# A gated cross-attention and expert kernel: one load placed earlier, and the last batch's way from its attention to its router written another way

## The chip, the cores and the metric

The kernel runs on one core of one Trainium2 chip. The metric is the time of one execution on the device in microseconds (us). PE is the engine of matrix products (TensorE), DVE is VectorE, ACT is ScalarE, POOL is GpSimd, and SP is the engine that issues most DMAs.

## The reference

`x` has 4 batches of 512 tokens of 256 channels. Attention has 16 heads of 16 channels and 1024 keys, 512 of them from the context. Then each token goes to its two best of 8 experts, each of which takes 256 tokens of each rank at most (`capacity`), in the order of the tokens.

```python
def attention(x, ctx):                       # x is layernormed
    q, k, v = heads(x @ w_qkv.T)
    k, v = concat(ctx_k, k), concat(ctx_v, v)
    return softmax(q * 16 ** -0.5 @ k.T) @ v @ w_proj.T + b_proj
x = x + tanh(g_xattn) * attention(layernorm(x), ctx)
xf = layernorm(x)
scores = softmax(xf @ router_w)
weights, experts = top_k(scores, 2)
for k in range(2):                           # capacity = tokens / 8, the rest is dropped
    y = dispatch(xf, experts[:, k])          # gelu(xe @ w1[e]) @ w2[e], scattered back
    out += y * weights[:, k]
x = x + tanh(g_ffn) * (out + bias)
```

## The kernel before, in words

**Attention** runs in 16 groups: 4 batches of 4 groups of 4 heads. A group is 16 steps, so there are 256 steps, `c` = 0 to 255. In a step PE makes two 128x512 score products (L1478), two products for the row maximum of a unit that is due 26 steps later (L1337, `LEAD`), and half of a product of exponentials and values (eight records of L1498). DVE takes a maximum over 1024 scores per step (L1069), ACT two exponentials (L903). `steps_at(c)` lists by hand what else belongs to a step; each engine runs through the same list and takes its own part, in that order. Semaphores tie the engines together, and each engine waits in the order of its own queue.

The queries and keys of a group come from DRAM in 12 DMAs (`load_group`, L425), issued by SP. They overwrite what the group four before had. Group `g+3` is loaded in group `g`: at its step 12 where `g % 4 == 1`, otherwise at step 1. The row maxima of group 4 (batch 1's first) are due from step 64 - 26 = 38 on, and PE waits there for its load. SP's list around it also has the fills of the expert slots (`slot_rows<-empty`, L392), the context of batch 3 (`ctxk<-ctx_kT` at step 20, L364, which POOL cuts in two at step 24 and SP stores at step 25) and the rows of shifts at step 7 of each group (L402). POOL makes the shifts (`neg_parts`), and PE needs them at the next group's first step.

**The last batch** can't hide its routing behind attention. From the last exponential on, a chain leads through all engines: attention output turned (`last_t1`), projected onto four banks (`last_proj1`, L1563), `x` added by DVE (L1143), moments (L1008), variance and Newton steps (L1015 to L1031), rows normalised by ACT and DVE (L942, L1036), turned (L1572), router logits (L1582, L1588), softmax over 8 experts (L1189 to L1196), the two best (L1202, L1207), the one-hot `hot` (L1211), ranks by PE (L1601), slots and `lays` (L1251), then PE places the rows of expert 0 with `lays` (L1633) and begins with the experts (L1659, L1671). Beside it, ACT and POOL cut expert 0's first weights in two (`w_hi` L825, `w_lo` L676, two pieces of 128x1024 by POOL), POOL makes `xd_lo` (L697) and scatters the rows (L681), and `keep_busy` (L1377) gives PE products that nobody reads.

## Time and profile before

| | us |
|---|---|
| median of 3 runs | 684.89 |
| lowest, highest | 678.75, 684.95 |
| the profiled execution | 681.63 |
| its span, first to last instruction | 679.9 |
| mean granted clock of PE | 0.984 of full |
| PE busy | 648.7 (95%) |
| DVE, ACT, POOL busy | 475.2, 441.7, 271.9 |

Outside the span lie 1.7 us. PE's busy share counts products that only keep it busy, and the time in which its clock is halved.

### The profile page before, as it was taken

The numbers are of one execution on the slowest core, as the hardware profiler recorded it, in microseconds if no ns is written. First come the engines' busy times: TensorE is split into PE (matmuls) and PEld (weight loads), VectorE is DVE, ScalarE is ACT, GpSimd is POOL, SyncE is SP. The second block draws the span as 40 slices with busy tenths as digits, with TensorE's granted clock in tenths as the row PEclk, the third lists the DMA queues.
The fourth block names the chain that finished last, engine by engine and source line by source line (L and its number), as shares of the span: only waits on it lengthen the run. The fifth ranks groups of instructions, "written<-read, shape, count | busy, mean of one in ns | idle before, by whom it ended". The sixth has DMA issues, their size and how long they took to land.

```text
span 679.9 us, 13044 instructions
## 1 busy us (share of the span) xinstructions
PE 648.7 (95%) x4976; PEld 379.8 (56%) x4976; DVE 475.2 (70%) x719; ACT 441.7 (65%) x789; POOL 271.9 (40%) x347
## 2 busy tenths in 40 slices
PE   8989997999999999999999999997999999999993
PEld 6536333343434334435333433436799899889983
DVE  7878997889568998667999699216656544644550
ACT  2413886788677888667888788764546644754550
POOL 6063344110254470245360220065765366447533
PEclk9989998899999999999999999999999999999997
DMA  7699629654107854005985000024175545535012
GB/s 253 217 182 189 207 80 196 136 106 71 32 1 191 145 127 70 3 1 166 146 242 72 2 2 2 1 93 155 43 245 155 143 95 140 170 95 143 9 18 31
DMA packets 49280, 74.42 MB, mean 109 GB/s; under 512 B 6796, under 2 KB 32501, under 8 KB 49224
## 3 DMA queue, kind: packets, MB, share of 16 engines
q1 hardware_dynamic: 42504, 64.05, 38.9%
q0 software_dynamic: 6720, 9.61, 7.1%
q8 instruction: 37, 0.61, 0.4%
q14 instruction: 19, 0.16, 0.1%
HBM read 46.86 MB, written 27.36 MB: 109 GB/s over the span
## 4 chain that ended last, share of the span: by engine, by line
PE 83%; DVE 7%; ACT 3%; issue 2%; DMA 2%; POOL 1%; SPq 1%; POOLq 0%; DVEq 0%
PE ps L1478 21%; PE ps L1498 19%; PE ps L1659 13%; PE ps L1671 12%; PE ps L1386 3%; PE ps L1337 2%; PE ps L1392 2%; DVE mx L1069 2%; PE ps L1541 2%; ACT pexp L903 2%; PE ps L1508 1%; ACT o_t L909 1%; PE ps L1532 1%; DVE stats L1008 1%; POOL out L787 1%
## 5 line engine op out<-in xcount | busy, mean ns | idle before, releaser
L1069 DVE TENSOR_REDUCE mx<-ps 128x1 f32<-128x1024 f32 x256 | 311.8, 1224 | 61.1 <-PE ps L1337 59.7
L903 ACT ACTIVATE pexp<-ps 128x512 f32<-128x512 f32 x512 | 277.9, 598 | 54.5 <-PE ps L1478 46.6
L1337 PE MATMUL ps<-k,q 48*128 48x512 f32 x512 | 187.0, 449 | 6.7 <-DMA k<-k_parts 3.4
L1478 PE MATMUL ps<-q,k 50*128 50x512 f32 x512 | 190.1, 449 | 0.5 <-DVE o_natT L1179 0.4
L1498 PE MATMUL ps<-pexp,v_ones 128*32 128x256 f32 x2048 | 165.1, 395 | 4.6 <-ACT o_t L909 4.1
L1478 PEld LDWEIGHTS ps<-q,k 50*128 50x128 f32 x512 | 78.1, 186 | 96.3 <-ACT pexp L903 54.6
L1498 PEld LDWEIGHTS ps<-pexp,v_ones 128*32 128x32 f32 x2048 | 41.0, 108 | 96.7 <-issue 72.6
L1337 PEld LDWEIGHTS ps<-k,q 48*128 48x128 f32 x512 | 77.0, 186 | 16.5 <-DVE mx L1069 7.1
L969 ACT ACTIVATE hid<-ps 128x512 f32<-128x512 f32 x64 | 38.4, 600 | 66.7 <-PE ps L1659 60.2
L552 POOL TENSOR_TENSOR neg_parts<-neg_m,held_p 16x128 fp32r<-16x128 f32 x16 | 6.2, 389 | 176.2 <-ACT neg_m L817 176.2
L1671 PE MATMUL ps<-w_hi,hid_hi 128*128 128x256 f32 x256 | 72.7, 284 | 0.0
L1290 DVE TENSOR_TENSOR hid_lo<-hid,hid_hi 128x512 fp32r<-128x512 f32 x64 | 46.2, 726 | 37.4 <-ACT hid_hi L971 37.4
L1671 PE MATMUL ps<-w_lo,hid_hi 128*128 128x256 f32 x256 | 71.9, 281 | 0.0
L1671 PE MATMUL ps<-w_hi,hid_lo 128*128 128x256 f32 x256 | 71.9, 281 | 0.0
L540 POOL TENSOR_TENSOR held_p<-held_p 128x1 f32<-128x1 f32 x67 | 28.5, 426 | 68.7 <-ACT x1T L817 31.4
L676 POOL TENSOR_TENSOR w_lo<-w_raw,w_hi 128x1024 fp32r<-128x1024 f32 x16 | 38.3, 2411 | 42.9 <-ACT w_hi L825 38.6
L787 POOL DMA_INDIRECT out<-y_sb,tok_u x32 | 49.9, 1558 | 9.2 <-issue 9.2
L1283 DVE TENSOR_SCALAR y_sb<-ps,xe 128x256 f32<-128x256 f32 x32 | 15.4, 482 | 50.8 <-PE ps L1671 50.8
L1659 PE MATMUL ps<-xeT_hi,w_hi 128*128 128x512 f32 x128 | 50.4, 394 | 0.0
L1659 PE MATMUL ps<-xeT_lo,w_hi 128*128 128x512 f32 x128 | 50.3, 393 | 0.0
L1659 PE MATMUL ps<-xeT_hi,w_lo 128*128 128x512 f32 x128 | 50.2, 392 | 0.0
L1671 PEld LDWEIGHTS ps<-w_hi,hid_hi 128*128 128x128 f32 x256 | 48.6, 190 | 0.4 <-DVE w_lo L1257 0.4
(172 smaller groups left out, 823.0 us busy)
## 6 DMA issues: line engine op xcount, KB each, us to landing
w_raw<-w SPq DMA_DIRECT2D x16, 1024.0 KB, 7.4
k<-k_parts SPq DMA_DIRECT2D x90, 128.0 KB, 4.9
q<-q_parts SPq DMA_DIRECT2D x90, 64.0 KB, 4.6
xe<-slot_rows SPq DMA_DIRECT2D x9, 518.0 KB, 4.5
slot_rows<-empty SPq DMA_DIRECT2D x16, 259.0 KB, 4.3
ctxk<-ctx_kT SPq DMA_DIRECT2D x4, 512.0 KB, 6.8
v_stash<-ctx_v SPq DMA_DIRECT2D x4, 512.0 KB, 7.7
k_parts<-ctx_hi SPq DMA_DIRECT2D x4, 512.0 KB, 3.5
```

What stands on the lines that cost most here:

```text
L540: return pool.tensor_tensor(held_p[:, k:k + 1], held_p[:, 9:10], held_p[:, 9:10], ALU.mult)
L676: pool.tensor_tensor(lo, raw, hi, ALU.subtract).then_inc(w1_lo, 1)
L787: pool.indirect_dma_start(out=out, out_offset=bass.IndirectOffsetOnAxis(ap=tok_u[k][:, s:s + 1], axis=0), in_=y_sb[k][:, s, :], in_offset= ...
L903: act.activation(buf[:, 2 * pair + j, :], scores_bank(st.n), ACT.Exp).then_inc(exp_done, 1)
L969: act.activation(hid[:, f % 4, :], bank(2 + f % 4), ACT.Gelu_apprx_tanh).then_inc(h_out, 1)
L1069: dve.reduce_max(mx[:, u // SLOTS_PER_GROUP % 2, at:at + 1], bank(2 * (u % 2), 2).rearrange("p a t -> p (a t)"), AX_X).then_inc(max_done, 1)
L1290: dve.tensor_tensor(hid_p[1][:, f, :], hid[:, f % 4, :], hid_p[0][:, f, :], ALU.subtract) \
L1337: mm = pe.matmul(bank(2 * (u % 2) + at), q6[rows, col, qt * P:(qt + 1) * P], k6[rows, col, at * 512:(at + 1) * 512], start=True, stop=True)
L1478: pe.matmul(scores_bank(st.n), k6[rows, col, kt * P:(kt + 1) * P], q6[rows, col, :], start=True, stop=True).then_inc(st_ready, 1)
L1498: mm = pe.matmul(bank(6)[hh * 2 * D:(hh + 1) * 2 * D, at], v_ones[:, n, g % G * HG + hh, :], pexp[n % NP][:, slot, at], start=(n == 0 and ...
L1659: mm = pe.matmul(bank(2 + f % 4), w1_p[k][a][:, c, f * P:(f + 1) * P], xeT[b][:, c, :], start=(c, a, b) == terms[0], stop=(c, a, b) == ter ...
L1671: mm = pe.matmul(bank(6 + s % 2)[:, 0:C], hid_p[a][:, f, s * P:(s + 1) * P], w2_p[k][b][:, f, :], start=(f, a, b) == terms[0], stop=(f, a, ...
```

## The change

- The load of group 4 is issued at step 17 (group 1, step 1) and no longer at step 28. Loads of the groups 8 and 12 stay.
- Last batch: PE adds `x` to the projection as a product with the identity (`add_x`). For that `w_p` is scaled by `tanh_g` once, by POOL, behind batch 2's projection. DVE takes the moments from the banks. ACT copies the sums to `x_sb`.
- Rows of the last batch are turned one by one as they come. `keep_busy` does 16, 0 and 5 products where it did 26, 4 and 6.
- In all batches the two best are found on the logits. The softmax comes behind that, over 8 shifted logits and the two best, and its weights behind the ranks. In the last batch the scatters now wait for them (`xd_done`).
- POOL cuts the first piece of expert 0's w1 where it did both, the second after DVE's two normalised rows.

```diff
-    if behind and s == (12 if g % G == 1 else 1) and g + 3 < NGROUP:
+    if behind and s == (12 if g in (G + 1, 2 * G + 1) else 1) and g + 3 < NGROUP:
         yield "load", g + 3
...
-                 9: ["last_x1_t"], 10: ["router", "router_t", "softmax", "top2", "expert_of", "ranks", "scatter0", "scatter1",
+                 9: ["last_x1_t"], 10: ["router", "router_t", "top2", "expert_of", "softmax", "ranks", "gates", "scatter0", "scatter1",
                       "residual"]}
...
-                            cut_w1(0, 0)
+                            cut_w1(0, 0, (0,))
                         if what == "router" and n == B - 1:
+                            pool.wait_ge(rows_by[1], 2)
+                            cut_w1(0, 0, (1,))
                             pool.wait_ge(xd_cut, 1)
...
+                            if n == B - 2 and half == 1:
+                                pool.tensor_scalar(w_p[:, :, :], w_p[:, :, :], tanh_g[:, 0:1], None, ALU.mult) \
+                                    .then_inc(wp_scaled, 1)
...
+                            for j in range(2):
+                                act.wait_ge(x1_read, j + 1)
+                                act.activation(x_sb[:, n * QT + 2 * j:n * QT + 2 * j + 2, :],
+                                               bank(2 - 2 * j, 2)[:, :, 0:C], ACT.Copy).then_inc(x1_kept, 1)
...
-                                rows = x_sb[:, n * QT + 2 * j:n * QT + 2 * j + 2, :]
                                 dve.wait_ge(last_ready, j + 1)
-                                link(dve.scalar_tensor_tensor(out=rows, in0=bank(2 - 2 * j, 2)[:, :, 0:C], scalar=tanh_g[:, 0:1], in1=rows,
-                                                              op0=ALU.mult, op1=ALU.add))
-                                hold()
-                                ins = moments(range(2 * j, 2 * j + 2), lambda t: x_row(n, t))
-                            link(ins)
+                                moments(range(2 * j, 2 * j + 2), lambda t: bank((2 + t) % QT)[:, 0:C]).then_inc(x1_read, 1)
+                            dve.wait_ge(x1_read, 2)
...
+                            if what == "last_proj1":
+                                add_x(n, (0, 1))
+                                pe.wait_ge(misc_free, turn.at())
...
+                            if what == "last_proj_3":
+                                add_x(n, (2, 3))
                         elif what == "last_x1_t":
-                            keep_busy(26, bank(6))
-                            pe.wait_ge(x1_done, rt.at(1))
-                            for k in range(2):
-                                for q in range(QT):
+                            keep_busy(16, bank(6))
+                            for q, by, count in ((2, 1, 1), (3, 1, 2), (0, 0, 1), (1, 0, 2)):
+                                pe.wait_ge(rows_by[by], count)
+                                for k in range(2):
...
+            def add_x(b, tiles):
+
+                pe.wait_ge(xb_done, B)
+                for t in tiles:
+                    pe.matmul(bank((2 + t) % QT)[:, 0:C], ident[:, :], x_sb[:, b * QT + t, :], start=False, stop=False)
```

SP around step 17, before: after the fills of steps 12 to 15 come the context load of batch 3, the shifts of group 2, the context's stores, fills, and then the load of group 4 (its first rows).

```order
L392 DMA slot_rows<-empty 128x2x259 x4
L364 DMA ctxk<-ctx_kT 128x2x512
L402 DMA q<-neg_parts 1x8x128 x4
L371 DMA k_parts<-ctx_hi 128x2x512
L371 DMA k_parts<-ctxk 128x2x512
L392 DMA slot_rows<-empty 128x2x259 x2
L425 DMA q<-q_parts 16x2x512
L425 DMA k<-k_parts 16x2x1024
```

The same place in the changed kernel (line numbers are 3 higher).

```order
L405 DMA q<-neg_parts 1x8x128 x4
L374 DMA k_parts<-ctx_hi 128x2x512
L374 DMA k_parts<-ctxk 128x2x512
L395 DMA slot_rows<-empty 128x2x259 x4
L428 DMA q<-q_parts 16x2x512
L428 DMA k<-k_parts 16x2x1024
```

SP in the changed kernel again, from the last of the load's twelve DMAs on.

```order
L428 DMA k<-k_parts 16x2x1024
L367 DMA ctxk<-ctx_kT 128x2x512
L405 DMA q<-neg_parts 1x8x128 x4
L374 DMA k_parts<-ctx_hi 128x2x512
L374 DMA k_parts<-ctxk 128x2x512
L395 DMA slot_rows<-empty 128x2x259 x4
```

The load stands directly behind the four fills: its twelve DMAs moved ahead of the context load, of the shifts of group 2 and of two stores.

DVE in the last batch, before, from `x` being added to the first Newton step.

```order
L1143 SCALAR_TENSOR_TENSOR x_sb<-ps,tanh_g,x_sb 128x512
L999 COPY held<-held 128x1
L1008 BN_STATS stats<-x_sb 128x6 x2
L1143 SCALAR_TENSOR_TENSOR x_sb<-ps,tanh_g,x_sb 128x512
L999 COPY held<-held 128x1
L1008 BN_STATS stats<-x_sb 128x6 x2
L999 COPY held<-held 128x1
L1015 BN_AGGR meanvar<-stats 128x2 x4
L1018 TENSOR_SCALAR var<-meanvar 128x4
L1019 TENSOR_SCALAR rstd<-var 128x4
L1028 SCALAR_TENSOR_TENSOR root_t<-rstd 128x4
```

DVE at the same place now.

```order
L1023 BN_STATS stats<-ps 128x6 x4
L1014 COPY held<-held 128x1
L1030 BN_AGGR meanvar<-stats 128x2 x4
L1033 TENSOR_SCALAR var<-meanvar 128x4
L1034 TENSOR_SCALAR rstd<-var 128x4
L1043 SCALAR_TENSOR_TENSOR root_t<-rstd 128x4
```

Two additions and two holds are gone, and the moments read `ps`, the banks.

DVE behind the router, before, from the maximum of the logits to `hot`.

```order
L1189 TENSOR_REDUCE lmax<-ps 128x4
L1190 TENSOR_TENSOR lshift<-ps,lmax 128x32
L1194 TENSOR_REDUCE lsum<-lexp 128x4
L1195 RECIPROCAL lsum<-lsum 128x4
L1196 TENSOR_TENSOR score<-lexp,lsum 128x32
L999 COPY held<-held 128x1
L1202 MAX top<-score 128x8 x4
L999 COPY held<-held 128x1
L1207 MAX_INDEX top_e<-top,score 128x8 x4
L1209 CAST top_ef<-top_e 128x8
L1211 TENSOR_TENSOR hot<-iota_e,top_ef 128x4x8 x2
```

Now:

```order
L1201 COPY logits<-ps 128x32
L1207 MAX top<-logits 128x8 x4
L1224 MAX_INDEX top_e<-top,logits 128x8 x4
L1226 CAST top_ef<-top_e 128x8
L1228 TENSOR_TENSOR hot<-iota_e,top_ef 128x4x8 x2
L1233 SCALAR_TENSOR_TENSOR base<-top_ef,slot_base 128x8
L1235 TENSOR_TENSOR lshift<-logits,top 128x4x8
L1237 TENSOR_TENSOR lshift<-top 128x4x2
```

The softmax left this place; its sum, reciprocal and product stand behind the last `lays`, ahead of `xeT_lo`.

PE at the end of attention, before.

```order
L1563 MATMUL ps<-w_p,o_natT 128x256
L1508 MATMUL ps<-ident,o_t 128x128 x4
L1563 MATMUL ps<-w_p,o_natT 128x256
L1551 MATMUL ps<-ident,o_nat 128x128 x4
L1563 MATMUL ps<-w_p,o_natT 128x256 x4
L1377 MATMUL ps<-ident 128x128 x26
L1572 MATMUL ps<-ident,xd_last 128x128 x8
```

Now:

```order
L1583 MATMUL ps<-w_p,o_natT 128x256
L1524 MATMUL ps<-ident,o_t 128x128 x4
L1583 MATMUL ps<-w_p,o_natT 128x256
L1643 MATMUL ps<-x_sb,ident 128x256 x2
L1567 MATMUL ps<-ident,o_nat 128x128 x4
L1643 MATMUL ps<-x_sb,ident 128x256 x2
L1583 MATMUL ps<-w_p,o_natT 128x256 x4
L1393 MATMUL ps<-ident 128x128 x16
L1594 MATMUL ps<-ident,xd_last 128x128 x8
```

Two products of `x_sb` stand ahead of the turn of `o_nat`, and two ahead of the last projection.

## Rows read from the trace of the kernel before

**Rows 1.** Timeline of PE, 84 to 136 us: start, us, line, operation [idle before <-releaser]

```profile
85.61 0.49 PE L1478 MATMUL ps<-q,k 50*128 50x512 f32 x1
...
106.42 0.49 PE L1478 MATMUL ps<-q,k 50*128 50x512 f32 x1
...
112.24 0.50 PE L1478 MATMUL ps<-q,k 50*128 50x512 f32 x1
116.14 0.79 PE L1337 MATMUL ps<-k,q 48*128 48x512 f32 x1 [3.40 <-DMA k<-k_parts]
...
134.94 0.49 PE L1478 MATMUL ps<-q,k 50*128 50x512 f32 x1
```

**Rows 2.** Windows: us, busy time of each engine (records), PEclk, DMA share, GB/s

```profile
45.00:50.00 5.00, 4.00 (x6) 1.46 (x6) 3.12 (x3) 0.05 (x1) 0.00 (x0) 0.66 1.07 149
115.00:125.00 10.00, 8.86 (x48) 2.88 (x48) 4.45 (x4) 4.12 (x8) 1.98 (x4) 0.50 1.01 163
```

**Rows 3.** Timeline of SP's issues, 80 to 118 us

```profile
84.17 0.53 SPq L364 DMA_DIRECT2D ctxk<-ctx_kT  x1
...
103.18 0.66 SPq L425 DMA_DIRECT2D q<-q_parts  x1
```

**Rows 4.** Page, part 6: issues, KB each, median us to landing

```profile
ctxk<-ctx_kT SPq DMA_DIRECT2D x4, 512.0 KB, 6.8
```

**Rows 5.** Timeline of POOL, 90 to 125 us

```profile
95.56 1.88 POOL L552 TENSOR_TENSOR ctx_hi<-ctxk,held_p 128x1024 fp32r<-128x1024 f32 x1
...
121.35 0.39 POOL L552 TENSOR_TENSOR neg_parts<-neg_m,held_p 16x128 fp32r<-16x128 f32 x1 [12.32 <-ACT neg_m L817]
```

**Rows 6.** Timeline of all engines, 457 to 480 us, last batch

```profile
458.79 0.66 PE L1551 MATMUL ps<-ident,o_nat 128*128 128x128 f32 x4 [0.38 <-DVE o_nat L1133]
...
460.13 1.99 PE L1563 MATMUL ps<-w_p,o_natT 128*128 128x256 f32 x8 [0.69 <-ACT o_natT L817]
...
461.11 4.71 POOL L676 TENSOR_TENSOR w_lo<-w_raw,w_hi 128x1024 fp32r<-128x1024 f32 x2 [0.20 <-ACT w_hi L825]
461.39 0.75 DVE L1143 SCALAR_TENSOR_TENSOR x_sb<-ps,tanh_g,x_sb 128x512 f32<-128x512 f32 x1 [2.65 <-PE ps L1563]
...
463.74 0.74 DVE L1008 BATCH_NORM_STATS2 stats<-x_sb 128x6 f32<-128x256 f32 x2
464.52 0.15 DVE L999 COPY held<-held 128x1 f32<-128x1 f32 x1
...
465.00 0.85 DVE L1018 TENSOR_SCALAR var<-meanvar 128x4 f32<-128x4 f32 x1
...
468.05 1.09 ACT L942 ACTIVATE xd_last<-x_sb,shift,rstd 128x256 f32<-128x256 f32 x2 [4.18 <-DVE shift L1172]
...
470.33 0.69 DVE L1150 COPY x1T<-ps 128x512 f32<-128x512 f32 x1 [1.66 <-PE ps L1572]
...
472.56 0.19 DVE L1189 TENSOR_REDUCE lmax<-ps 128x4 f32<-128x32 f32 x1 [1.55 <-PE ps L1588]
...
474.01 0.36 DVE L1202 MAX8 top<-score 128x8 f32<-128x8 f32 x4
...
474.40 0.15 DVE L999 COPY held<-held 128x1 f32<-128x1 f32 x1
...
475.35 0.29 DVE L1211 TENSOR_TENSOR hot<-iota_e,top_ef 128x32 bf16<-128x32 f32 x2
...
478.00 1.66 DVE L1251 TENSOR_SCALAR lays<-slot_no,base 128x256 fp32r<-128x256 f32 x6
```

**Rows 7.** Line L1018 alone: duration ns min/median/max, first and last start

```profile
L1018 DVE TENSOR_SCALAR var<-meanvar x7: 170/172/850, 7.0 to 465.0; 128x4 f32<-128x4 f32 x6, 128x8 f32<-128x8 f32 x1
```

**Rows 8.** Timeline of POOL, 470 to 508 us

```profile
471.51 2.17 POOL L697 TENSOR_TENSOR xd_lo<-xd_last,xd_hi 128x1024 fp32r<-128x1024 f32 x1 [5.69 <-ACT xd_hi L950]
...
497.86 4.80 POOL L676 TENSOR_TENSOR w_lo<-w_raw,w_hi 128x1024 fp32r<-128x1024 f32 x2 [4.30 <-DMA out<-x_sb]
```

**Rows 9.** Timeline of PE, first product of expert 1's hidden layer

```profile
506.02 0.39 PE L1659 MATMUL ps<-xeT_hi,w_hi 128*128 128x512 f32 x1
```

More of the change, by code:

```diff
@@ L114 @@
 ROUTE_AT = {9: ["attn_t0"], 10: ["attn_t1"], 11: ["proj0"], 13: ["proj1"], 14: ["stats0"], 16: ["stats1"],
[L115 to L116 removed]
+            18: ["variance", "norm"], 24: ["x1_t0"], 25: ["x1_t1"], 27: ["router"], 28: ["router_t"], 30: ["top2"],
+            32: ["expert_of"], 33: ["softmax"], 34: ["ranks"], 36: ["gates"], 40: ["scatter0", "scatter1"], 51: ["residual"]}
 LATE_ROUTE_AT = {9: ["attn_t0"], 10: ["attn_t1"], 11: ["proj0"], 13: ["proj1"], 38: ["stats0", "stats1"],
                  39: ["variance", "norm"], 44: ["x1_t0"], 46: ["x1_t1"], 47: ["router"], 49: ["router_t"],
[L121 removed]
+                 50: ["top2"], 52: ["expert_of"], 53: ["softmax"], 54: ["ranks"], 55: ["gates"], 56: ["scatter0", "scatter1"],
                  62: ["residual"]}
@@ L233, in build @@
         neg_parts = sb("neg_parts", [SLOTS_PER_GROUP, NPART, P], F32R, phase1)
-        lmax = sb("lmax", [P, QT], F32, phase1)
-        lshift = sb("lshift", [P, QT, E], F32, phase1)
-        lexp = sb("lexp", [P, QT, E], F32, phase1)
+        logits = sb("logits", [P, QT, E], F32, phase1)
+        lshift = sb("lshift", [P, QT, E + TOPK], F32, phase1)
+        lexp = sb("lexp", [P, QT, E + TOPK], F32, phase1)
         lsum = sb("lsum", [P, QT], F32, phase1)
-        score = sb("score", [P, QT, E], F32, phase1)
+        score = sb("score", [P, QT, TOPK], F32, phase1)
         top = sb("top", [P, QT, 8], F32, phase1)
@@ L670, in normalise, with cut_w1 @@
                 ins.then_inc(xn_done, 1)
-            def cut_w1(n, k):
-                for j, (lo, raw, hi) in enumerate(zip(pieces(w1_p[k][1]), pieces(w1_raw[k]), pieces(w1_p[k][0]))):
+            def cut_w1(n, k, which=(0, 1)):
+                parts = list(zip(pieces(w1_p[k][1]), pieces(w1_raw[k]), pieces(w1_p[k][0])))
+                for j in which:
+                    lo, raw, hi = parts[j]
                     pool.wait_ge(w_hi, n * 4 + (j + 1))
@@ L1188, in steps @@
                             lg = misc(turn.n)[:, 0:P].rearrange("p (q e) -> p q e", e=EW)[:, :, 0:E]
-                            link(dve.tensor_reduce(lmax[:, :], lg, AX_X, ALU.max))
-                            dve.tensor_tensor(lshift[:, :, :], lg, per_row(lmax[:, :], E, [P, QT, E]),
-                                              ALU.subtract).then_inc(misc_free, 1)
+                            dve.tensor_copy(logits[:, :, :], lg).then_inc(misc_free, 1)
+                            dve.wait_ge(misc_free, turn.at())
                         elif what == "top2":
-                            dve.wait_ge(lexp_done, n + 1)
-                            link(dve.tensor_reduce(lsum[:, :], lexp[:, :, :], AX_X, ALU.add))
-                            link(dve.reciprocal(lsum[:, :], lsum[:, :]))
-                            link(dve.tensor_tensor(score[:, :, :], lexp[:, :, :],
-                                                   per_row(lsum[:, :], E, [P, QT, E]), ALU.mult))
-                            hold()
                             if n == B - 1:
@@ L1201, in steps @@
                             for t in range(QT):
-                                ins = dve.max(top[:, t, :], score[:, t, :])
+                                ins = dve.max(top[:, t, :], logits[:, t, :])
                             link(ins)
+                        elif what == "gates":
+                            dve.wait_ge(lexp_done, n + 1)
+                            link(dve.tensor_reduce(lsum[:, :], lexp[:, :, 0:E], AX_X, ALU.add))
+                            link(dve.reciprocal(lsum[:, :], lsum[:, :]))
+                            ins = dve.tensor_tensor(score[:, :, :], lexp[:, :, E:E + TOPK],
+                                                    per_row(lsum[:, :], TOPK, [P, QT, TOPK]), ALU.mult)
+                            if n < B - 1:
+                                ins.then_inc(score_done, 1)
+                            else:
+                                link(ins)
+                                dve.tensor_scalar(xd_last[:, :, C:C + TOPK], score[:, :, :], tanh_g[:, 1:2], None, ALU.mult)
+                                dve.tensor_copy(xd_last[:, :, C + TOPK:ROW].rearrange("p q o -> p (q o)"),
+                                                token_no[:, n * QT:(n + 1) * QT]).then_inc(xd_done, 1)
                         elif what == "expert_of":
-                            hold()
                             for t in range(QT):
-                                ins = dve.max_index(top_e[:, t, :], top[:, t, :], score[:, t, :])
+                                ins = dve.max_index(top_e[:, t, :], top[:, t, :], logits[:, t, :])
                             link(ins)
@@ L1624, in first_rows @@
             def first_rows():
-                keep_busy(6, bank(6))
+                keep_busy(5, bank(6))
                 pe.wait_ge(xd_cut, 2)
```

47 lines of the change are left out of this document (25 added, 22 removed).

## Prediction

> **What bounds the kernel now.** I read PE's timeline first, since PE is busy 95% of the span and a stall of PE can't be made up later. In attention the same place of two groups that follow each other is 106.42 - 85.61 = 20.81 us apart, and the next such place comes only after 134.94 - 106.42 = 28.52 us [rows 1]. Between them PE makes its first product of step 38 at 112.24 and then waits 3.40 us for the keys of group 4. It comes back slower: the first product takes 0.79 us where it took 0.50. The windows say why: the granted clock is 0.50 of full from 115 to 125 us, that is 1.2 GHz, after an idle PE [rows 2]. So this one wait costs 28.52 - 20.81 = 7.7 us: about half of it is waiting, half the clock.
>
> The second place is the chain of waits behind the last exponential. From 457 to 480 us the timeline shows one engine working and the others waiting for it [rows 6]. Every 0.1 us cut out of that chain is 0.1 us of the kernel, as the experts behind it keep PE busy to the end. So the two parts of the change lie where time can be won.
>
> **Part 1, the load.** Before, SP issues the context load at 84.17, right behind the four fills, and the first DMA of group 4's load at 103.18 [rows 3]. PE is released about 13 us later, at 116.1 [rows 1]. Now the load stands directly behind these fills. It waits for the scores of group 0, which PE has finished by then: the place at 85.61 is the start of step 18, a step takes 1.23 to 1.30 us, so step 16 began near 83.1. The load starts at about 84.2, and if it takes the same 13 us among other transfers it has landed at 97. PE wants it at 112.24: 15 us of cover. The whole 7.7 us should go. What is late next at this place? DVE works nearly without a gap in these groups, but it does so in the 20.81 us too, so the bound in its place is already in that number.
>
> The load is put ahead of others. The context load of batch 3 is issued some 12 x 0.5 = 6 to 7 us later, at 91; with its 6.8 us [rows 4] it lands at 98 to 99. POOL began to cut it at 95.56, so POOL's queue moves by some 3 us [rows 5]. Behind the cut stand the biases and the rows of batch 2, then the shifts of group 3. POOL had been idle 12.32 us before these, since 109.0 [rows 5]; now it is done at 112.3. The shifts are asked for earlier too: PE's turn of the maxima comes two steps after 112.24, so POOL has its input near 115.6. 3.3 us of cover are left. SP's queue holds the shifts of group 2, which are ready at 95 and find SP free, then the context's stores and the load of group 5, each later by 3 us at most and due tens of us later. I cost all that at nothing. Bounds for part 1: 6.5 (a smaller wait comes back) to 7.7.
>
> **Part 2, the last batch, along the chain** [rows 6].
>
> PE's additions: the last projection, four products of 128x256, takes 1.99 us, so one costs 0.45 to 0.5. Two go ahead of the turn of `o_nat`, where PE had idled 0.38 us; two go ahead of the last projection, where it had idled 0.69. The projection starts 0.5 us later (0.3 to 0.8).
>
> Moments: DVE began at 461.39 and came to its hold at 464.52. Now the first pair can be read at 461.9, the second pair is there 0.9 later, at 462.8, and two moments take 0.74. No moment from a bank is in the trace; DVE's other reads of banks are no slower than 0.1 us each beyond that, so I take 0.8. The hold comes at 463.6: 0.9 us won, with the 0.5 already paid (0.5 to 1.1).
>
> Variance: this tiny operation took 0.85 us where all others of its line took 0.17 [rows 6, 7]. It ends at 465.85; POOL's two pieces of w1 end at 461.11 + 4.71 = 465.82. So it waited for POOL. Now POOL cuts only one piece there, over at about 463.9, and the variance comes at 464.1: 0.7 us won, with 0.2 us to spare (0.3 to 0.7).
>
> Rows: from ACT's start on its rows to DVE's copy of the turned ones went 470.33 - 468.05 = 2.28 us: 1.09 for the rows, then all eight turns. Now only the last row's two turns remain behind ACT. Four turns took 0.66 and eight about 1.1, so two take 0.45; the piece is 1.09 + 0.5 = 1.6: 0.65 us won (0.4 to 0.8). ACT has two copies of 128x512 more to do first; at 0.7 each, as DVE's of the same size [rows 6], they fit in its 4.18 us of idle time, less the 1.6 us won above and the 0.5 of delay.
>
> The router: from `lmax` at 472.56 to the first maximum at 474.01 went 1.45 us; a copy of the logits of 0.2 takes its place, 1.2 won. The second hold (0.15, at 474.40) goes too: together 1.4 us (1.2 to 1.5).
>
> A cost on the other side: `xd_lo` of POOL takes 2.17 us [rows 8]. It ran beside the softmax. Now the second piece of w1 goes ahead of it, from the end of DVE's rows, so that it ends only near 471.8 in a chain that is 2.2 us ahead. The cast of the experts' numbers is then due at 471.4. A tensor_scalar waited for POOL in [rows 6]; the tiny copies of `held` under the same POOL work took 0.15 as always. The cast lies between these; I take 0.2 us lost (0 to 0.4).
>
> The Trainium skill says that GpSimd shares its SBUF interfaces with VectorE and contends with DVE instructions in a 2-port perf mode or with two SBUF inputs (GPSIMD Engine Reference, section 8, Key points). The slow variance agrees with the first half. By the second half `hot`, with two inputs in SBUF, would wait too, and the sum would be 0.2 us worse. No row shows that half.
>
> Behind `hot`, DVE's order is as long as before. The new sum, reciprocal and product of the softmax stand behind the `lays`, which end at 478.00 + 1.66, while DVE's next work waits for PE and ACT anyhow. But the scatters now wait for them: some 2.6 us later against the chain. What hangs on the scatters: the residual, its store, then POOL's pieces of w1 for expert 1, over at 497.86 + 4.80 = 502.66 [rows 8]. PE wants them at 506.02 [rows 9]. 3.4 us of cover less 2.6: still hidden, at nothing, with 0.7 left. Without that cover each us would be paid in full. POOL's scaling of `w_p` falls in a time when it idles and is wanted 2 groups later; the routing of the other batches changes by a few 0.2 us steps on DVE beside PE. Both at nothing (0.5 either way).
>
> Part 2: 0.9 + 0.7 + 0.65 + 1.4 - 0.2 = 3.45 us (1.5 to 4.5).
>
> **The sum.** 681.63 - 7.7 - 3.45 = 670.5 us for an execution like the profiled one. The median of the runs shown, 684.89, lies 3.3 above it, the lowest 2.9 below. I can't see which stretch varies. The half clock is one candidate: some 10 us of it belong to the stall that goes, and about 3.4 us (0.66 in five us) to the prologue, which stays [rows 2]. So I put three quarters of the 3.3 to what goes and add 0.8: 671.3 us.
>
> **Rivals.** (a) The wait moves: POOL is late with group 3's shifts and PE waits at step 48. For it: POOL's queue is moved, 3.3 us of cover. Against: the context must land 3 us later than its median says. If it lands 8 us late, PE waits 5 us and loses its clock again: 671.3 + 7 = 678. (b) PE's clock falls in the tail. PE idles there in short pieces, with ten products less to bridge them. Before, it idled as much and was granted 1.0 until the experts began. If it falls, 10 us at half clock cost about 4: 675.5. (c) The scatters' delay outgrows its cover, at expert 1's weights: 1 to 2 us, 673. (d) The load isn't what the wait is about, or the transfers are so crowded at 84 us that nothing is won: 679. Against: the row names the keys. (e) Slower than before: only the shift chain could do it. PE would have to wait over 7.5 us at step 48, plus the clock's 4, so the context would have to land 14 us late, at 112. The price is then 11.5, the result 683 and more. Nothing in the rows comes near.
>
> **How the numbers follow.** Chances: forecast 0.74, (a) 0.06, (b) 0.08, (c) 0.07, (d) 0.03, (e) 0.02. The forecast's own bounds are 669 to 674.5, from the bounds of the terms and of the spread. To hold the time 8 times in 10 the range must reach over (c) and some way to (b), and below, as the lowest run lies 3 us under the profile: 667.5 to 676. About 1% is what a measurement of this kernel can tell from no change. 1% is 6.8 us; the forecast is a gain of 11 us on the same execution, and (b) and (c) are still over it. Within 1% lie (a), (d) and an unlucky forecast: 0.11. Slower 0.02, faster 0.87.
>
> **What would show it.** The DMA wait before the maxima of group 4 gone, granted clock 1.0 from 85 to 160 us, groups 20.8 us apart; POOL's shifts for group 3 ready by 116; no new wait at step 48. In the tail: PE's last projection 0.5 us later against the last exponential, variance 0.17, rows' turns starting while ACT still works, 1.6 us from DVE's logits to `hot`, and PE's first product of `lays` 3.5 us nearer to the last exponential. Expert 1's weights ready less than 1 us ahead of PE. I am wrong if the stall's time comes back in attention, or if PE's clock falls between 455 and 490.

## The result, and the profile after

| | median, us | runs, us | profiled execution (span) |
|---|---|---|---|
| before | 684.92 | 678.75 to 688.08 | 681.63 (679.9) |
| after | 674.90 | 673.46 to 676.09 | 675.05 (673.3) |

The ratio is 0.9882, 95% interval 0.984 to 0.9925: faster by 10 us. 671.3 was predicted. The measured median lies 0.4 us above the forecast's own bounds (669 to 674.5) and inside the wide range (667.5 to 676). Both places that the change aimed at gave what the prediction had worked out, or more. Then 6.6 us were given back in the experts, where the prediction had put nothing.

**The stall is gone.** PE's timeline of the changed kernel, in the form of [rows 1] (its line L1478 is L1494 now):

```profile
83.71 0.49 PE L1494 MATMUL ps<-q,k 50*128 50x512 f32 x1
...
104.51 0.49 PE L1494 MATMUL ps<-q,k 50*128 50x512 f32 x1
...
125.31 0.49 PE L1494 MATMUL ps<-q,k 50*128 50x512 f32 x1
```

The second distance is 20.80 us where [rows 1] has 28.52: 7.7 us. The first place comes 1.9 us earlier, the last 9.6. The windows, as in [rows 2], show the granted clock at 1.00 behind the old stall; that the prologue has 1.00 too is where the 1.9 us come from. No part of the change touches it, and it changes from one execution to the next: in the profiled executions further down, numbers 1, 4, 5, 6 and 10 have 1.00 from 45 to 50 us, the others 0.67 to 0.73. Of the kernels without the stall, those with 1.00 make the last product of the values at 445.7 to 446.6 us, the others at 447.4 to 448.2. So two kernels can differ by some 1 to 2.5 us before their last batch begins, and what they differ by behind it is better read as a distance within each trace.

```profile
45.00:50.00 5.00, 4.23 (x16) 2.19 (x17) 3.80 (x4) 0.70 (x3) 0.36 (x1) 1.00 1.08 140
...
115.00:125.00 10.00, 10.00 (x104) 3.70 (x103) 9.95 (x10) 8.84 (x17) 0.63 (x2) 1.00 0.53 139
```

SP's issues, for [rows 3], and under them POOL's rows for [rows 5]:

```profile
82.00 0.68 SPq L428 DMA_DIRECT2D q<-q_parts  x1
...
114.52 2.65 SPq L405 DMA_DIRECT2D q<-neg_parts  x4
```

```profile
95.00 1.90 POOL L555 TENSOR_TENSOR ctx_hi<-ctxk,held_p 128x1024 fp32r<-128x1024 f32 x1 [1.31 <-DMA ctxk<-ctx_kT]
...
113.58 0.39 POOL L555 TENSOR_TENSOR neg_parts<-neg_m,held_p 16x128 fp32r<-16x128 f32 x1 [5.09 <-ACT neg_m L827]
```

The load stands at 82.00 instead of 103.18. The context waits 1.3 us on POOL. The shifts of group 3 are not late: POOL idles 5.09 us until its input is there.

**The tail.** The same stretch as [rows 6], all engines. The last product of the values is 9.20 us earlier than before (446.34 for 455.54), the first of `lays` 13.20 (464.96 for 478.16): the tail is 4.0 us shorter.

```profile
446.34 1.07 PE L1514 MATMUL ps<-pexp,v_ones 128*32 128x256 f32 x16 [0.37 <-ACT pexp L913]
...
452.38 1.63 DVE L1023 BATCH_NORM_STATS2 stats<-ps 128x6 f32<-128x256 f32 x4 [2.84 <-PE ps L1583]
454.04 0.15 DVE L1014 COPY held<-held 128x1 f32<-128x1 f32 x1
...
454.51 0.17 DVE L1033 TENSOR_SCALAR var<-meanvar 128x4 f32<-128x4 f32 x1
...
456.95 1.09 ACT L957 ACTIVATE xd_last<-x_sb,shift,rstd 128x256 f32<-128x256 f32 x2 [1.03 <-DVE shift L1182]
...
458.57 0.69 DVE L1160 COPY x1T<-ps 128x512 f32<-128x512 f32 x1 [1.07 <-PE ps L1594]
...
460.80 0.19 DVE L1201 COPY logits<-ps 128x32 f32<-128x32 f32 x1 [1.54 <-PE ps L1611]
...
462.12 0.17 DVE L1226 CAST top_ef<-top_e 128x8 f32<-128x8 uint32 x1
...
462.33 0.29 DVE L1228 TENSOR_TENSOR hot<-iota_e,top_ef 128x32 bf16<-128x32 f32 x2
...
464.96 0.47 PE L1661 MATMUL ps<-lays,xd_hi 128*128 128x512 f32 x1 [0.37 <-DVE lays L1267]
...
467.15 0.17 DVE L1220 COPY xd_last<-token_no 128x4 f32<-128x4 f32 x1
```

**The experts.** From the first product of `lays` to the end of the span went 679.9 - 478.16 = 201.7 us before and 673.3 - 464.96 = 208.3 after. PE's waits, in total us, times and longest, show two that weren't there:

```profile
PE ps L1699 <- DVE y_sb L1299: 2.6, 1, 2.6
PE ps L1687 <- POOL w_lo L681: 2.4, 1, 2.4
...
PE ps L1699 <- DVE hid_lo L1306: 0.5, 1, 0.5
```

To find their cause, here is first the kernel before in this place, POOL, SP and DVE together (start, us, engine, line, operation):

```profile
489.75 3.00 DVE L1290 TENSOR_TENSOR hid_lo<-hid,hid_hi 128x512 fp32r<-128x512 f32 x1 [0.37 <-ACT hid_hi L971]
489.78 2.41 POOL L772 TENSOR_TENSOR x_sb<-x_sb,bias_row 128x1024 f32<-128x1024 f32 x1
492.67 1.21 DVE L1257 TENSOR_TENSOR w_lo<-w_raw,w_hi 128x1024 fp32r<-128x1024 f32 x1
492.74 0.83 POOL L775 DMA_DIRECT2D out<-x_sb  x1
494.15 0.41 SPq L407 DMA_DIRECT2D w_raw<-w  x1
...
513.63 1.23 POOL L540 TENSOR_TENSOR held_p<-held_p 128x1 f32<-128x1 f32 x1 [2.30 <-DMA out<-y_sb,tok_u]
```

and then the changed kernel:

```profile
477.13 1.22 DVE L1273 TENSOR_TENSOR w_lo<-w_raw,w_hi 128x1024 fp32r<-128x1024 f32 x1
...
479.32 4.83 DVE L1306 TENSOR_TENSOR hid_lo<-hid,hid_hi 128x512 fp32r<-128x512 f32 x3 [0.37 <-ACT hid_hi L986]
479.94 2.44 POOL L782 TENSOR_TENSOR x_sb<-x_sb,bias_row 128x1024 f32<-128x1024 f32 x1
...
482.62 0.41 SPq L410 DMA_DIRECT2D w_raw<-w  x1
...
482.94 0.83 POOL L785 DMA_DIRECT2D out<-x_sb  x1
...
491.60 4.74 POOL L681 TENSOR_TENSOR w_lo<-w_raw,w_hi 128x1024 fp32r<-128x1024 f32 x2 [7.83 <-DMA out<-x_sb]
...
496.39 0.50 PE L1687 MATMUL ps<-xeT_hi,w_hi 128*128 128x512 f32 x1 [2.43 <-POOL w_lo L681]
...
505.54 1.81 POOL L797 DMA_INDIRECT out<-y_sb,tok_u  x1 [0.16 <-issue]
505.56 0.37 SPq L410 DMA_DIRECT2D w_raw<-w  x1
...
513.93 0.18 POOL L543 TENSOR_TENSOR held_p<-held_p 128x1 f32<-128x1 f32 x1 [6.58 <-DMA out<-y_sb,tok_u]
514.14 2.29 DVE L1292 CAST tok_u<-xe 128x4 uint32<-128x4 f32 x1 [1.85 <-POOL held_p L543]
516.87 0.38 PE L1699 MATMUL ps<-w_hi,hid_hi 128*128 128x256 f32 x1 [2.63 <-DVE y_sb L1299]
```

SP may load expert 2's weights (1 MB and 1 MB) once DVE has cut the last piece of expert 0's `w2`. Before, one `hid_lo` of DVE took 3.00 us beside POOL's residual add, where the median is 0.69. The cut behind it ended at 493.88, and the loads were issued at 494.15, 1.41 us **behind** the store of the residual. Now the residual add comes when this cut is long over (478.35). The loads wait only for the scattered rows that stand ahead of them in SP's queue, and go out 0.32 us **ahead** of the store. From the store's issue to POOL's pieces of `w1` went 497.86 - 492.74 = 5.12 us before, and 491.60 - 482.94 = 8.66 now. The scatters started 0.81 us behind the first product of `lays` before, 3.27 now: 2.46 us late. From their start to the store's issue it took 14.71 us for 13.77, 0.9 more, and the store took 3.5 more. So the pieces are over 31.4 us behind the first product of `lays` where it was 24.5, 6.9 later. PE wants them 1.1 us later than before, since expert 0's first stage is slower by that much. 6.9 - 1.1 = 5.8, against the cover of 3.4 us that the prediction had worked out: 2.4 missing, and PE waits 2.43.

The second wait has the same pattern once more. The rows of expert 0 are added late, and the last of the four adds is issued at 505.54, 0.02 us ahead of SP's next weight loads (505.56). Both come out of the same cut of `w2` by DVE (504.11 to 505.33): it releases the loads, and POOL's one-element operation ahead of the add, 1.26 us long from 504.12, ends with it. POOL then waits 6.58 us for the add to land. Before, the last add was issued at 509.78, 5.25 us ahead of the loads (515.03), and the wait was 2.30. POOL's next pieces of `w1` therefore start as late as 514.07 and fall beside DVE's cast of `tok_u`, which takes 2.29 us instead of 0.16 to 0.19, and PE waits 2.63 for the `y_sb` that follow.

### The profile page after: what moved, and what is told of

It reads as the page before. It is cut to its first block, busy times and chain, and to the rows that moved or that the text cites. A ratio compares the mean times of both kernels' runs of the same rounds, so it can differ in the third digit from the quotient of the medians.

```text
span 673.3 us, 12999 instructions
## 1 busy us (share of the span) xinstructions
PE 642.5 (95%) x4954; PEld 377.4 (56%) x4954; DVE 474.2 (70%) x711; ACT 442.5 (66%) x791; POOL 276.0 (41%) x348
## 4 chain that ended last, share of the span: by engine, by line
PE 76%; DVE 9%; issue 5%; POOL 4%; ACT 3%; DMA 2%; POOLq 0%; DVEq 0%
PE ps L1494 21%; PE ps L1514 19%; PE ps L1687 10%; PE ps L1699 10%; PE ps L1402 3%; DVE mx L1084 3%; PE ps L1408 2%; PE ps L1353 2%; POOL out L797 2%; ACT pexp L913 2%; PE ps L1557 2%; DMA out<-x_sb 1%; ACT o_t L919 1%; PE ps L1524 1%; POOL slot_rows L686 1%
## 5 line engine op out<-in xcount | busy, mean ns | idle before, releaser
L1494 PE MATMUL ps<-q,k 50*128 50x512 f32 x512 | 188.0, 445 | 0.6 <-DVE o_natT L1191 0.4
L1353 PE MATMUL ps<-k,q 48*128 48x512 f32 x512 | 185.0, 445 | 3.1 <-DVE mx L1084 3.1
L1514 PE MATMUL ps<-pexp,v_ones 128*32 128x256 f32 x2048 | 163.4, 391 | 4.8 <-ACT o_t L919 4.3
L1494 PEld LDWEIGHTS ps<-q,k 50*128 50x128 f32 x512 | 77.4, 184 | 95.3 <-ACT pexp L913 54.2
L543 POOL TENSOR_TENSOR held_p<-held_p 128x1 f32<-128x1 f32 x67 | 28.8, 430 | 72.5 <-ACT x1T L827 31.4
```

Source lines behind the costliest of these rows:

```text
L543: return pool.tensor_tensor(held_p[:, k:k + 1], held_p[:, 9:10], held_p[:, 9:10], ALU.mult)
L1353: mm = pe.matmul(bank(2 * (u % 2) + at), q6[rows, col, qt * P:(qt + 1) * P], k6[rows, col, at * 512:(at + 1) * 512], start=True, stop=True)
L1494: pe.matmul(scores_bank(st.n), k6[rows, col, kt * P:(kt + 1) * P], q6[rows, col, :], start=True, stop=True).then_inc(st_ready, 1)
L1514: mm = pe.matmul(bank(6)[hh * 2 * D:(hh + 1) * 2 * D, at], v_ones[:, n, g % G * HG + hh, :], pexp[n % NP][:, slot, at], start=(n == 0 and ...
```

## The experiments

The kernel before was run beside each set: medians 683.23 us (experiments 1 to 4), 682.84 (5 to 8) and 688.17 (9 to 11). Most of its runs go from 678 to 690 us, single ones up to 708, while those of a kernel without the stall stay within 5 us, mostly within 3.5. So kernels are compared by their own medians too. The theory before the first runs: the lost 6.6 us come from the scatters, which wait for the softmax behind `lays`. Rivals: the shorter chain itself, or POOL's moved pieces.

**1. The load alone.** The kernel before, with the changed line of part 1.

```
-    if behind and s == (12 if g % G == 1 else 1) and g + 3 < NGROUP:
+    if behind and s == (12 if g in (G + 1, 2 * G + 1) else 1) and g + 3 < NGROUP:
```

> The kernel before with the earlier load of group 4 alone. Theory (the load gives its full 7.7 us, and the change loses time only behind the scatters): the wait of PE on the keys of group 4 gone, groups 20.8 us apart, experts as before; 7.7 us faster, ratio 0.989. Rival (the load gives less than it seems, since later waits take it back): ratio 0.993 or more, and the two places of the following group are more than 21 us apart.

672.2 us, ratio 0.9838 (0.9781 to 0.9895): faster than the whole change. Part 1 is worth 11.0 us of the median. The profiled executions are 9.5 apart: 7.7 at the stall (20.80 us between its two places for 28.52), and 2.0 before it, in the prologue, which isn't its doing; the tail gives 0.6 back. No wait for `w_lo` or `y_sb`; from `lays` to the end 201.5 us. One thing more: PE's clock fell in the tail. The window from 460 us of this kernel, and the same of the changed one:

```profile
460.00:465.00 5.00, 3.74 (x32) 3.08 (x31) 1.99 (x11) 2.05 (x4) 2.17 (x1) 0.66 0.00 0
```

```profile
460.00:465.00 5.00, 3.92 (x46) 3.54 (x42) 3.42 (x27) 0.52 (x3) 2.17 (x1) 1.00 0.00 0
```

Its tail took 23.18 us for 22.62 before, so the clock cost some 0.6 us.

**2. The tail alone.** The changed kernel with that line as before.

> The changed kernel with the load of group 4 back at step 28. Theory: from the last exponential to the first product of lays 4.0 us shorter than before, but 6.6 us lost in the experts' stage, of which 2.4 and 2.6 us are PE's waits on w_lo and on y_sb: 2 to 3 us slower than before, ratio 1.003 to 1.004. Rival (the losses of the experts' stage come with the load, by other transfers' places): 4 us faster, ratio 0.994.

684.34 us, ratio 1.0008 (0.9962 to 1.0054). The tail has 18.62 us, as in the changed kernel, 4.0 less than before, and all of it is lost again: from `lays` to the end it takes 206.9 us, some 5 more than before. PE waits 2.15 for `w_lo`, and behind that wait its clock falls (0.74 from 505 to 510, 0.91 from 510 to 515). The long wait for `y_sb` that was expected is not there: the last add goes out 2.8 us ahead of the loads and lands in 2.36. It is 1.1 us slower than the kernel before where 2 to 3 were expected. So part 2 as it stands is worth nothing, and next to part 1 it costs 674.9 - 672.2 = 2.7 us.

**3. The gates ahead of the ranks.** The changed kernel, softmax and gates of the last batch in front of the ranks again, so that the scatters can start as before.

```
-  ... "top2", "expert_of", "softmax", "ranks", "gates", "scatter0", "scatter1",
+  ... "top2", "expert_of", "softmax", "gates", "ranks", "scatter0", "scatter1",
```

> The changed kernel, in the last batch the softmax's sum, reciprocal, product and the gates stand ahead of the ranks, so that the scatters don't wait behind the lays. Theory (the scatters' delay of 2.5 us is the root of the losses): first product of lays 0.9 us later against the last exponential (five small operations of DVE, of which PE's ranks hide some), the scatters begin 0.8 us behind the first product of lays instead of 3.3, the waits on w_lo and y_sb gone; 5 to 6 us faster than the changed kernel, ratio 0.978 to 0.981. Rival (the shorter tail itself brings the store of the rows and the weights' transfers together, whatever the scatters do): the waits stay over 3 us in sum, and the kernel is as fast as the changed one or 1 us slower.

670.47 us, ratio 0.9796 (0.9741 to 0.9851). That is 4.4 us faster than the changed kernel, where 5 to 6 were expected. The `lays` come 0.6 us later in the chain, and the experts have their 202.0 us, 6.3 less than in the changed kernel; the prologue of the profiled execution has its slow clock again (0.73). SP, POOL and DVE of this kernel:

```profile
478.59 3.02 DVE L1306 TENSOR_TENSOR hid_lo<-hid,hid_hi 128x512 fp32r<-128x512 f32 x1 [0.37 <-ACT hid_hi L986]
...
481.53 1.21 DVE L1273 TENSOR_TENSOR w_lo<-w_raw,w_hi 128x1024 fp32r<-128x1024 f32 x1
...
481.60 0.83 POOL L785 DMA_DIRECT2D out<-x_sb  x1
...
483.01 0.41 SPq L410 DMA_DIRECT2D w_raw<-w  x1
...
486.94 4.79 POOL L681 TENSOR_TENSOR w_lo<-w_raw,w_hi 128x1024 fp32r<-128x1024 f32 x2 [4.51 <-DMA out<-x_sb]
```

It is the picture of before again, the store 1.41 us ahead of the loads, 5.34 us to the pieces.

**4. The pieces ahead of the store's end.** The changed kernel; POOL cuts expert 1's `w1` before it waits for the store.

```
+            cut_w1(1, 1)
             pool.wait_ge(res_out, B * 16)
```

(The loop's call for the odd experts moves to the end of its body and by one pair of experts on, and the call behind the loop goes.)

> The changed kernel, POOL cuts expert 1's first weights before it waits for the stored rows of the output, and no more behind it (the order of POOL's other work stays). Theory (PE's wait on w_lo is POOL's wait for the store, 8.7 us long): the wait on w_lo (2.4 us) gone; the additions of expert 0's rows begin 4.7 us earlier, so the wait on y_sb (2.6) goes too; 5 us faster than the changed kernel, ratio 0.980 to 0.982. Rival (POOL or the transfers are too full for it anyway): only the first wait goes, 2.4 us, ratio 0.985.

677.49 us, ratio 0.99 (0.9863 to 0.9936): slower than the changed kernel, where both theories had it faster or equal. The pieces now start at 484.14 and run beside DVE's `hid_lo`:

```profile
479.68 9.67 DVE L1306 TENSOR_TENSOR hid_lo<-hid,hid_hi 128x512 fp32r<-128x512 f32 x3 [0.36 <-ACT hid_hi L986]
...
484.14 4.66 POOL L681 TENSOR_TENSOR w_lo<-w_raw,w_hi 128x1024 fp32r<-128x1024 f32 x2
...
489.40 0.58 PE L1699 MATMUL ps<-w_hi,hid_hi 128*128 128x256 f32 x1 [4.83 <-DVE hid_lo L1306]
```

Three operations of 0.69 us took 9.67. The longest took 5.52, about POOL's two pieces (4.66) and its own time. PE waited 4.83 us for them. Behind that wait PE's clock falls too (0.65 from 485 to 490, 0.67 to 495). The wait for the store had kept POOL off DVE there.

**5. The gates hidden.** Number 3, with the gates in one operation less, the token copy under PE's router products, and `base` behind the exponential's inputs.

```
+  dve.scalar_tensor_tensor(out=xd_last[:, :, C:C + TOPK], in0=lexp[:, :, E:E + TOPK], scalar=tanh_g[:, 1:2],
+                           in1=per_row(lsum[:, :], TOPK, [P, QT, TOPK]), op0=ALU.mult, op1=ALU.mult).then_inc(xd_done, 1)
```

> The kernel of e3 with the gates in three operations ahead of the ranks: sum, reciprocal and one product that writes gates times tanh into the rows; the token numbers are copied while DVE waits for the turned rows, and the shifted logits go ahead of the slots' base. Theory (the delay of the scatters is gone already, what is left of the detour stands on the chain): the products of lays begin 0.7 us earlier against the last exponential than in e3, everything behind is the same; 0.6 to 0.8 us faster than e3, ratio to the kernel before 0.977 to 0.980. Rival (DVE's order here doesn't matter, PE's ranks end last): same as e3.

668.70 us, ratio 0.981 (0.9768 to 0.9853), the fastest of all kernels run: 6.2 us below the changed one. PE waits 0.60 for `lays` (0.98 in number 3), the scatters start 0.80 behind. Of the 1.8 us below number 3 little is the edit's, though. The tail is 0.34 us shorter (18.89 for 19.23) where 0.6 to 0.8 were expected, and the experts take 201.9 us; the profiled executions are 2.0 apart, 1.6 of it before the last batch, by the clock of the prologue.

**6. Both pieces of `w1` together.** Number 3, with POOL's pieces in one as before the change.

> The kernel of e3 with POOL's two pieces of w1 where they were before, together. Theory (VectorE's two-read operations wait for POOL): the variance takes 0.8 to 1.6 us where it took 0.17, since the run of both pieces now reaches beyond its start by more than before; the whole 0.7 to 1.4 us slower than e3. Rival (the long variance of before has another cause): 0.17 us and no difference.

672.34 us, ratio 0.9862 (0.982 to 0.9905), 1.9 us slower than number 3. The tails of the profiled executions are 22.0 and 19.2 us, 2.8 apart, where 0.7 to 1.4 were expected. The variance waits for POOL again, and longer than before, since it comes earlier:

```profile
454.15 2.39 DVE L1031 TENSOR_SCALAR var<-meanvar 128x4 f32<-128x4 f32 x1
```

PE waits 2.7 us for the rows and then has half its clock (0.66 from 460 to 465).

**7. The scatters late in the old tail.** Number 1 and nothing of part 2, but the gates and the token copy behind `lays`, with three linked copies to come to the same delay.

> The kernel of e1 (earlier load, last batch as before) with the gates and token numbers of the last batch written behind the lays, three small copies ahead of the token numbers to fill the time, and the scatters waiting for them: the scatters alone are 2.3 us later. Theory (the scatters' delay is what costs, not the shorter chain): PE waits on hid_lo and w_lo, and on y_sb one expert later, as in the changed kernel; 4 to 7 us slower than e1. Rival (the shorter chain is needed for it, as it brings POOL's work and the transfers nearer to PE): under 1.5 us slower than e1.

680.36 us, ratio 0.9982 (0.9953 to 1.001): 8.2 us slower than number 1, more than the 4 to 7 expected. From `lays` to the end the traces have 209.0 us for 201.5, 7.5 more; the rest is the prologue's clock (the last product of the values comes 1.7 us later), less 0.6 in the tail. The tail is the long one, the scatters start 3.2 us behind `lays`, and the slow store and the wait for `w_lo` come with them. The wait for `y_sb` doesn't: the last add goes out 4.7 us ahead of the loads and lands in 2.33.

```profile
497.65 4.70 POOL L676 TENSOR_TENSOR w_lo<-w_raw,w_hi 128x1024 fp32r<-128x1024 f32 x2 [8.86 <-DMA out<-x_sb]
...
502.40 0.79 PE L1658 MATMUL ps<-xeT_hi,w_hi 128*128 128x512 f32 x1 [3.20 <-POOL w_lo L676]
```

So neither the shorter chain nor the moved pieces are needed for the loss. Here PE comes back at half clock (0.66 from 500 to 510, first product 0.79 us), which in the changed kernel it does not (0.50). It stands in the place of the wait for `y_sb`, and the price is larger than there.

**8. `x` added by DVE.** Number 3 without PE's additions, moments from the rows.

> The kernel of e3 with x added by DVE as before (four products of PE, the scaling of w_p and ACT's copies gone). Theory (the moments from the banks win 0.9 us net of PE's additions): variance 0.9 us later against the last exponential, all behind it as much; but POOL's first piece then ends well ahead of it; 0.9 us slower than e3. Rival (PE's additions cost what DVE's cost): same within 0.3 us.

672.55 us, ratio 0.9851 (0.9808 to 0.9895), 2.1 us slower than number 3; 0.9 was expected. The tail is 21.86 us for 19.23, 2.6 longer: 1.3 until PE begins to turn the rows, by DVE's work, and 1.3 behind it, by PE's clock, which falls as in number 1 (0.52 from 460 to 465, router products 1.08 us for 0.65). That is rival (b), in a kernel beside the changed one. The fewer warming products needn't be the reason: this kernel has 16, number 1 has all 26, and number 3 with 16 keeps its clock.

**9. The loads behind the store.** The changed kernel, with one wait more on SP, ahead of the loop that loads the weights of expert 2 and later ones.

```
+            sp.wait_ge(res_out, B * 16)
             with sp.Fori(0, (E - 2) // 2) as j:
```

> The changed kernel, with one wait more on SP: the loads of expert 2's weights wait until the store of the last residual has landed. POOL's side stays: the scatters start 3.3 us behind the first product of lays, the residual add and the store come where they came. In the traces so far the store is issued either 1.4 us ahead of these loads (5.1 to 5.3 us until POOL cuts expert 1's weights) or 0.3 us behind them (8.6 to 9.7 us), nothing between. Theory A (the order of the two in the queues decides): the store takes 5.1 to 5.3 us again, the pieces of w1 end near 493 against PE's 494, the 2.4 us of waiting goes and with it the late adds of expert 0's rows: 669.5 to 671. Theory B (the delay of the scatters in itself fills the cover, and the store is slow because it is late, whatever is queued ahead of it): store 8 us or more, 674 to 676.

670.75 us, ratio 0.9803 (0.9686 to 0.992): 4.2 us faster than the changed kernel, although the scatters start as late as there (3.26 us behind `lays`).

```profile
484.42 0.83 POOL L786 DMA_DIRECT2D out<-x_sb  x1
...
489.54 4.81 POOL L682 TENSOR_TENSOR w_lo<-w_raw,w_hi 128x1024 fp32r<-128x1024 f32 x2 [4.30 <-DMA out<-x_sb]
```

5.12 us to the pieces, as before the change; the waits for `w_lo` and `y_sb` are gone, only the 0.4 for `hid_lo` stays. From `lays` to the end it takes 202.5 us: 5.9 of the 6.6 lost are back. DVE's work beside the store is that of the changed kernel (three `hid_lo` in 4.82 us, 4.83 there), so it isn't DVE that makes the store slow there. This is theory A. A late store is not slow; one that shares the DMA engines with 2 MB of weights is.

**10 and 11. The store later.** Number 3, with three and with six tiny linked POOL operations between the last residual add and its store.

> The version with gates ahead of ranks (670.5 us), and three tiny linked POOL operations (about 0.35 us each, 1.05 us) between the residual add and its store. The store is then still issued some 0.3 us ahead of the loads of expert 2's weights. Theory A (order decides): 5.1 to 5.5 us for the store, pieces of w1 about 2 us ahead of PE, no time lost: 670 to 671. Theory B (the later the store, the longer it takes, by degrees): the store takes 6.5 to 7.5 us, cover about zero, 670.5 to 672.

> The same with six such operations (2.1 us). The store is then issued some 0.7 us behind the loads. Theory A: 8.5 us or more until POOL cuts the pieces, so 2.1 + 3.4 = 5.5 us against a cover of 3.1: PE waits 2.4 us for w_lo and expert 0's adds are late, 674 to 676. Rival (a plain cover of 3.1 us, as the prediction counted it): 2.1 us fit in it, no time lost, 670 to 671.

674.35 us, ratio 0.9865 (0.9743 to 0.9987), and 675.15 us, ratio 0.987 (0.9753 to 0.9987). The first did not do what it was to do: the operations cost about 0.7 us each there, not 0.35, so its store too is behind the loads. SP and POOL of number 10 (number 11 has the loads at 483.45, the store at 486.21, the pieces at 493.60):

```profile
481.45 0.41 SPq L410 DMA_DIRECT2D w_raw<-w  x1
...
482.74 0.83 POOL L787 DMA_DIRECT2D out<-x_sb  x1 [0.30 <-POOL held_p L543]
...
491.03 4.74 POOL L681 TENSOR_TENSOR w_lo<-w_raw,w_hi 128x1024 fp32r<-128x1024 f32 x2 [7.46 <-DMA out<-x_sb]
```

In the time it gave it missed what either theory expected, since its store was not where it should be; as a point on the curve it counts. Number 11 has the time that theory A gave, but its store took 7.39 us, not 8.5 or more. Number 11 is also the second kernel with the long wait for `y_sb` (2.0 us), and again its last add (507.48) goes out 0.02 us ahead of the loads (507.50) and POOL waits 5.96 us for it. In all kernels without that wait the loads come 2.7 us or more behind the last add, which lands in 2.3 to 2.9. All kernels in one table, with the store's issue against that of the loads, the time from the store's issue to the first operation behind its landing on POOL, PE's wait for `w_lo`, and the time from the first product of `lays` to the end of the span.

| kernel | store against loads, us | store, us | PE waits for `w_lo`, us | `lays` to end, us |
|---|---|---|---|---|
| before | 1.41 ahead | 5.12 | 0 | 201.7 |
| 1, 3, 5, 6, 8 | 1.41 ahead in each | 5.15 to 5.34 | 0 | 201.5 to 202.0 |
| 9 | loads 5.3 later | 5.12 | 0 | 202.5 |
| after | 0.32 behind | 8.66 | 2.43 | 208.3 |
| 2 | 0.32 behind | 8.61 | 2.15 | 206.9 |
| 4 | 0.31 behind | 8.53 | pieces came first | 209.6 |
| 7 | 0.30 behind | 9.69 | 3.20 | 209.0 |
| 10 | 1.29 behind | 8.29 | 2.1 | 206.0 |
| 11 | 2.76 behind | 7.39 | 2.7 | 207.3 |

1.41 us ahead costs next to nothing, 0.3 us behind 3.4 us or more, and further behind a little less; that part of the loads is through by then would explain it, but no run shows it. No kernel has the store between 1.4 us ahead and 0.3 behind, so whether the time rises there at once or by degrees stays open, as does why number 7's store took 1 us more than the others at its place.

## Why the prediction was wrong

By its steps:

- **Part 1, 7.7 us: right.** 28.52 against 20.80 us between the places, clock 1.00, no new wait, POOL's shifts in time. The load was issued at 82.00 and PE no longer waits for it. The shifts had more room than the 3.3 us of the prediction: POOL began the context's cut at 95.00 and not some 3 us behind 95.56, and idled 5.09 us before the shifts.
- **The moments and PE's additions, 0.9: more, 1.3.** The hold ends 454.19 - 446.34 = 7.85 us behind the last product of the values, 464.67 - 455.54 = 9.13 before. PE's additions cost less than the 0.5 us: the projection starts at 451.22, 4.88 behind that product, before it was 460.13, 4.59. That is 0.3.
- **The variance, 0.7: right**, 0.17 us instead of 0.85, and number 6 shows POOL's piece as its cause.
- **Rows 0.65, router 1.4: right,** 0.66 and 1.26. From ACT's start on the rows to DVE's copy 458.57 - 456.95 = 1.62 us (2.28 before), from `logits` to `hot` 1.53 against the 2.79 from `lmax` to `hot`.
- **The cast's 0.2: not there.** POOL's `xd_lo` ran from 460.08 to 462.25; the cast began at 462.12, 0.13 us before that end, and took 0.17 us, so it was too near to the end to show much. `hot`, of which the prediction wrote that it "would wait too", began only at 462.33, so it says nothing. But what "no row shows" was to be seen in the trace of before: `hid_lo`, with two inputs in SBUF, took 3.00 us beside the residual add. The Trainium skill (GPSIMD Engine Reference, section 8, Key points) names this pair, and its page SBUF — State Buffer (section SBUF: two separate sides) speaks of an exclusive lock for a whole instruction. The 3.00 us before agree with it, as that `hid_lo` ended 0.56 us behind the residual add, and so do the 9.67 us of number 4.
- **The tail as a whole: 4.0 us for 3.45.**
- **The failed step:** "But the scatters now wait for them: some 2.6 us later against the chain ... still hidden, at nothing, with 0.7 left." The scatters' delay was 2.46 us, as predicted, and the cover of 3.4 was counted right for a store of 5.1 us: number 9, with that store, has no wait. What failed is the term of nothing: it cost 6.6 us. The store's duration was carried over as if it were a property of the store. It depended on which transfer was issued first. By the traces that order hung on a collision of POOL and DVE that the delay undid; no run took this collision away alone. Rival (c) named the place and priced it at 1 to 2 us. It counted the missing cover, not the slower store (3.5), nor the second wait behind it (2.6).
- **The spread, 0.8 us added: not there.** It put three quarters of the 3.3 us to the stall and left the rest as something that stays. The runs put most of it to the stall: kernels without it vary by half as much at most, number 2, which has it, varies as the kernel before does, and part 1 alone brought 11.0 us of the median for 9.5 between the profiled executions. The changed kernel's profiled execution lies at its own median, 675.05 and 674.90.

Against the profiled execution the account closes: 681.63 - 1.9 (prologue) - 7.7 (stall) + 0.4 (lost somewhere between 197 and 350 us, in the routing and scaling of the other batches, which number 1 doesn't show) - 4.0 (tail) + 6.6 (experts) = 675.0. Without the 6.6 it would be 668.4; number 5, which has the tail and not the loss, measured 668.7. So the miss of 3.6 us looks smaller than the step that failed. The 6.6 and the 0.4 were partly paid back by things that the prediction had not seen: 1.9 by the prologue's clock, which is luck, 0.8 by the spread, 0.55 by the longer gain in the tail.

Of the 6.6 us, 2.43 and 2.63 are PE's two long waits. Some 1.1 us are lost in the first stage of expert 0: its first `y_sb` comes 20.0 us behind `lays` for 18.9, PE's wait of 0.45 for `hid_lo` in it. Some 0.4 us are not placed. The way to the second wait, from the last add issued together with the loads to DVE's late cast, is read from times: the changed kernel and number 11 have it, no other kernel has the meeting or the wait. Number 9 shows a late cast too, 2.23 us beside the pieces of `w1`, at a place where PE had time for it. No run moved the last add alone.

## What to carry to other kernels

A step that is moved off the critical path takes with it all that waits for it: follow that to the transfers it issues, and look which other transfers are issued within a few us of them. A duration read from the trace holds only as long as the order in the queues does; when a delay carries one issue past another, price the wait with the slow duration too, and look for the same meeting again one stage later. And where a vector operation with both inputs in SBUF is many times its median, find the GpSimd operation beside it before you trust any margin around it. Compare two kernels by distances between the same places in both traces: a stretch that no edit touched moved the whole time by 1 to 2.5 us here.

## What the runs showed of the hardware

- A DVE tensor_tensor of 128x512 with both inputs in SBUF takes 0.69 us alone and 3.00 to 5.52 us beside POOL's 128x1024 operations; it ends behind them. Tiny ones of one input are hit as well: `var` (128x4) 0.85 and 2.39 us for 0.17, a cast of 128x4 2.23 to 2.30 for 0.16 (the changed kernel, numbers 9 and 11). The moments read from PSUM (1.63 us for four, from 452.38) and the one-element copy behind them (0.15) were not slow beside POOL's piece of `w1`, which ran from 452.18 to 454.56.
- A store of 1024 elements a partition (512 KB by the profile's table of issues) from POOL's queue took 5.1 us from issue to its release, 8.3 to 9.7 us when SP had issued 2 MB of loads 0.3 to 1.3 us ahead of it, and 7.4 when they were 2.8 us ahead. For the last row add of expert 0 POOL waited 2.3 to 2.9 us when such loads came 2.7 us or more behind it, and 6.0 and 6.6 when they came 0.02 us behind.
- PE's granted clock fell to half in the tail when it had waited 2.0 to 2.7 us for the rows (numbers 6 and 8), but also in number 1, where that wait was 1.2 us, as it was before, where the clock stayed at 1.00. After waits for `w_lo` of 2.43 us (the changed kernel) and 2.7 (number 11) it stayed at 1.00, and it fell after 2.1 (number 10), 2.15 (number 2) and 3.20 (number 7). Only where it stayed did the long wait for `y_sb` follow. What decides between these the runs don't tell.
- Tiny linked POOL operations took 0.6 to 0.7 us each beside DVE's `hid_lo` and its cut of `w2` (numbers 10 and 11), where they take 0.19 us alone, 0.35 with their link.
